# Rounding weight tiles in PSUM, and taking low parts from TensorE and ScalarE

**Profiler page.** The page is one execution under the profiler, slowest core; times in us unless marked ns, Lnnn a source line. Parts: engine busy times, 40 slices in busy tenths (PEclk is TensorE's granted clock), DMA queues, the critical chain, the costliest instruction groups (busy, mean ns, idle before and its releaser), DMA issues.

```text
span 873.3 us, 12207 instructions
## 1 busy us (share of the span) xinstructions
PE 768.7 (88%) x3816; PEld 586.8 (67%) x3824; DVE 608.5 (70%) x1102; ACT 442.2 (51%) x1083; POOL 330.1 (38%) x298
## 2 busy tenths in 40 slices
PE   2788887766676968999999999999999999999998
PEld 1566666552243556777787777877777877777775
DVE  5999879966888755765666756667656666656655
ACT  2645444442443446556555556655565656545520
POOL 2445456544766545233322333322333223224320
PEclk9799999887988989999999999999999999999999
DMA  8633233126000003310312202103103102000002
GB/s 295 207 121 109 92 114 113 49 87 203 0 1 1 1 28 82 109 37 14 108 25 61 59 24 84 48 12 84 48 12 108 36 0 61 13 1 1 1 1 96
DMA packets 52234, 55.60 MB, mean 64 GB/s; under 512 B 7576, under 2 KB 33304, under 8 KB 52192
## 3 DMA queue, kind: packets, MB, share of 16 engines
q1 hardware_dynamic: 52192, 55.09, 20.2%
HBM read 44.59 MB, written 10.49 MB: 63 GB/s over the span
## 4 chain that ended last, share of the span: by engine, by line
PE 56%; ACT 3%; DVE 2%; POOL 1%; issue 1%; DVEq 0%; ACTq 0%; POOLq 0%
PE c_q L170 6%; PE c_q L168 6%; PE c_q L169 6%; PE c_ot L1495 6%; PE c_o L168 6%; PE c_o L169 6%; PE c_o L170 6%; PE c_s L1482 6%; PE c_pt L1489 3%; ACT pr L1265 1%; POOL wo_lo L1250 1%; DVE nmax L1343 0%; ACT pT L1272 0%; DVE oT_lo L1354 0%; PE c_o L1609 0%
## 5 line engine op out<-in xcount | busy, mean ns | idle before, releaser
L1219 POOL TENSOR_TENSOR pn<-pr,rinv 128x512 f32<-128x512 f32 x64 | 66.6, 1040 | 335.8 <-DVE rinv L1350 335.8
L1265 ACT ACTIVATE pr<-sc_m,nmax 128x128 f32<-128x128 f32 x256 | 99.7, 391 | 111.8 <-DVE nmax L1345 111.8
L168 PE MATMUL c_o<-wo_hi,oT_hi 128*128 128x512 f32 x256 | 107.8, 421 | 3.3 <-DVE oT_lo L1354 3.3
L169 PE MATMUL c_o<-wo_lo,oT_hi 128*128 128x512 f32 x256 | 102.0, 398 | 0.0
L170 PE MATMUL c_o<-wo_hi,oT_lo 128*128 128x512 f32 x256 | 101.7, 397 | 0.0
L168 PE MATMUL c_q<-xT_hi,split 128*128 128x512 f32 x240 | 99.5, 415 | 0.0
L170 PE MATMUL c_q<-xT_hi,split 128*128 128x512 f32 x240 | 94.7, 395 | 0.0
L169 PE MATMUL c_q<-xT_lo,split 128*128 128x512 f32 x240 | 94.1, 392 | 0.0
L1482 PEld LDWEIGHTS c_s<-raw 128*128 128x128 f32 x512 | 67.4, 193 | 31.4 <-issue 31.3
L146 POOL TENSOR_TENSOR r_sin<-r_swap,tab 128x512 f32<-128x512 f32 x64 | 82.3, 1286 | 9.2 <-ACT r_swap L141 8.5
L151 DVE TENSOR_TENSOR r_cos<-c_q,tab 128x512 f32<-128x512 f32 x60 | 41.5, 691 | 62.9 <-ACT r_swap L141 62.9
(11 more groups left out here) (257 smaller groups left out, 1844.9 us busy)
## 6 DMA issues: line engine op xcount, KB each, us to landing
raw<-in_L_xattn_wq_dram SPq DMA_DIRECT2D x32, 256.0 KB, 4.6
wo_raw<-in_L_xattn_wo_dram SPq DMA_DIRECT2D x28, 256.0 KB, 2.7
kt_scratch<-k_rot SPq DMA_DIRECT2D x16, 256.0 KB, 2.1
v_scratch<-v_out SPq DMA_DIRECT2D x16, 256.0 KB, 2.3
raw<-kt_scratch SPq DMA_DIRECT2D x8, 512.0 KB, 3.7
raw<-v_scratch SPq DMA_DIRECT2D x8, 512.0 KB, 5.0
raw<-in_L_ffn_w_down_dram SPq DMA_DIRECT2D x8, 344.0 KB, 3.7
raw<-in_L_ffn_w_gate_dram SPq DMA_DIRECT2D x10, 256.0 KB, 4.2
```

The costliest lines, as they stand in the source:

```text
L168: pe.matmul(out_ap, lhs[0], rhs[0], start=start, stop=False)
L169: pe.matmul(out_ap, lhs[0], rhs[1], start=False, stop=False)
L1219: pool.tensor_tensor(pn[:, :, :], pr[:, :, :], rinv[:, :].unsqueeze(2).broadcast_to([P, R, S]), ALU.mult).then_inc(s_nrm, 1)
L1265: last = act.activation(pr[:, h, :], sc_m[:, h, :], ACT.Exp, bias=nmax[:, 1, h:h + 1], scale=L1_SCALE, accum_out=rsum[:, h:h + 1])
```

**Starting point.**

| | before |
|---|---|
| median of 3 runs | 876.67 us (873.44 to 877.1) |
| the profiled execution | 875.12 us, span 873.3 us |
| busy over the span: TensorE, VectorE, ScalarE, GpSimd | 88%, 70%, 51%, 38% |
| first stage, 0 to 200 us, busy: TensorE, VectorE, ScalarE, GpSimd | 140.15, 167.87, 91.05, 90.60 us |

**Task.**

```python
x = x + tanh(g_xattn[0]) * L0_xattn(ctx, ctx, layernorm(x))      # softmax(key @ query^T / 8, over keys) @ value
x = x + tanh(g_ffn[0]) * L0_ffn(layernorm(x), w_gate, w_up, w_down)
x = x + tanh(g_xattn[1]) * L1_xattn(layernorm(x), ctx, ctx, mask, wq, wk, wv, wo)   # 32 query heads, 8 KV heads, rope
x = x + tanh(g_ffn[1]) * L1_ffn(layernorm(x), ...)                # base matrix + sparsemax-routed LoRA

def quant_elem(x, mbits):                    # weights: mbits = 1 (values up to 6)
    e = max(floor(log2(max(abs(x), 2**-30))), 0)
    step = exp2(e - mbits)
    return clip(round(x / step) * step, -max_norm, max_norm)

def mx_quant(x, mbits):                      # blocks of 32 along the last dimension
    amax = max(abs(block))
    scale = exp2(floor(log2(amax)) - 2)
    return quant_elem(block / scale, mbits) * scale

def L0_ffn(x):                               # w_gate, w_up: 1376 x 512; w_down: 512 x 1376
    inter = silu(mx_quant(x, 3) @ mx_quant(w_gate, 1).T) * (mx_quant(x, 3) @ mx_quant(w_up, 1).T)
    return mx_quant(inter, 3) @ mx_quant(w_down, 1).T
```

**Patch.** The change rounds the weights in PSUM. VectorE puts the values onto the grid in place and stops there. TensorE transposes them as 128x128 blocks into a PSUM bank and adds the transposed, negated grid offset with a second product, so that the bank holds the rounded values. The scales of a tile are transposed by a small product, copied by ScalarE, spread over their blocks of 32 by products with a 0/1 matrix into a second bank, and copied by ScalarE into the place of the weights; VectorE then clips the bank and multiplies by that copy, in parts of 512 columns (two for a gate/up tile, three for a down tile). The raw tiles get five buffers in place of three.

Low parts of transposed activations (context, input of the first attention, output of the second stage) are formed by a product with minus the identity that subtracts the high part in PSUM, and ScalarE copies the remainder. The loads of the mask and the arithmetic on it move from the first stage to the second. The core of the diff:

```diff
+        def transposed(pe, bank_ap, src_ap):
+            for c in range(C):
+                last = pe.matmul(bank_ap[:, c * P:(c + 1) * P], src_ap[:, c * P:(c + 1) * P], ident, start=c == 0, stop=c == C - 1,
+                                 is_transpose=True)
+            return last
+        def less_high(pe, bank_ap, hi_ap):
+            return pe.matmul(bank_ap[:, :], minus[:, :], hi_ap, start=False, stop=True, skip_group_check=True)
...
...
# ScalarE
+                    def x_lo(b):
+                        act.wait_ge(s_xrem, b + 1)
+                        act.activation(xb_lo[:, :, :], by_chunk(bt[:, :]), ACT.Copy).then_inc(s_xlo, 1)
+                    def scales_back(t, p):
+                        if p >= parts(t):
+                            return
+                        act.wait_ge(s_wsT, part_no(t, p) + 1)
+                        dst, rest = part_dst(t, p), part_rest(t, p)
+                        last = act.activation(dst, part_src(t, p, b_ws), ACT.Copy)
...
                             act.activation(xb_hi[:, :, :], by_chunk(bt[:, :]), ACT.Copy).then_inc(s_xhi, 1)
+                        scales_back(t - 2, 0)
                         if 0 <= t - 2 < B:
                             b = t - 2
                             act.wait_ge(s_max, b + 1)
                             act.activation(sim_p[:, :], bs[:, 0:P], ACT.Exp, bias=sm[:, 1:2], scale=L0_SCALE,
...
...
# VectorE
-                        a = mark(dve.tensor_scalar(m, m, 1.5 * GRID, None, ALU.max))
-                        if t + 2 < NT:
-                            block_max(t + 2)
-                        return a
+                        return mark(dve.tensor_scalar(m, m, 1.5 * GRID, -1.0, ALU.max, ALU.mult))
...
-                        return mark(dve.scalar_tensor_tensor(u, u, -6.0, w_m[0:r, t % 2, 0:n], ALU.max, ALU.add))
-                    def off_grid(t, a):
...
+                        dve.scalar_tensor_tensor(u, u, -6.0, w_m[t % WB][0:r, 0:n], ALU.max, ALU.subtract).then_inc(s_won, 1)
+                    def to_weights(t, p):
+                        if p >= parts(t):
+                            return
+                        dve.wait_ge(s_wT, part_no(t, p) + 1)
+                        dve.wait_ge(s_wsTc, part_no(t, p) + 1)
+                        dst, rest = part_dst(t, p), part_rest(t, p)
+                        last = dve.scalar_tensor_tensor(dst, part_src(t, p, b_wq), 6.0, dst, ALU.min, ALU.mult)
...
                         if 0 <= w < NT:
                             a = grid(w)
+                        to_weights(t - 2, 0)
+                        if 0 <= w < NT - 2:
+                            block_max(w + 2)
                         if 0 <= b2 < B:
                             dve.wait_ge(s_sim, b2 + 1)
                             c = mark(dve.tensor_reduce(sm[:, 0:1], bs[:, 0:P], AX_X, ALU.max))
                         if 0 <= w < NT:
-                            a = onto_grid(w, a)
+                            onto_grid(w, a)
...
-                        if 0 <= w < NT:
-                            a = off_grid(w, a)
...
-                        if 0 <= w < NT:
-                            to_weights(w, a)
...
-                        if t < 2:
-                            for b in range(4 * t, 4 * t + 4):
-                                split_ctx_lo(b)
+                        to_weights(t - 2, 1)
...
-                        if 0 <= t - 1 < B:
-                            dve.wait_ge(s_xhi, t)
-                            dve.tensor_tensor(xb_lo[:, :, :], by_chunk(bt[:, :]), xb_hi[:, :, :].bitcast(F32),
-                                              ALU.subtract).then_inc(s_xlo, 1)
...
+                        to_weights(t - 2, 2)
...
...
# TensorE
+                        for o, i, n in part_chunks(t, p):
+                            last = pe.matmul(b_ws[0:n, o:o + r], w_spread[0:nb, i:i + n], w_sT[0:nb, t % 2, 0:r], start=True, stop=True)
+                        last.then_inc(s_wsT, 1)
+                        pe.wait_ge(s_won, t + 1)
+                        for o, i, n in part_chunks(t, p):
+                            cols = slice(i, i + n)
+                            pe.matmul(b_wq[0:n, o:o + r], w_x[t % RB][0:r, cols], ident[0:r, 0:r], start=True, stop=False,
+                                      is_transpose=True)
+                            last = pe.matmul(b_wq[0:n, o:o + r], w_m[t % WB][0:r, cols], ident16[0:r, 0:r], start=False, stop=True)
+                        last.then_inc(s_wT, 1)
...
+                            transposed(pe, bt, xn[:, :]).then_inc(s_xT, 1)
+                        transpose_weights(t - 2, 0)
                         if 0 <= u < UNITS:
...
+                        if 0 <= b1 < B:
+                            pe.wait_ge(s_xhi, b1 + 1)
+                            less_high(pe, bt, xb_hi[:, :, :]).then_inc(s_xrem, 1)
+                        transpose_weights(t - 2, 1)
                         if 0 <= b2 < B:
                             pe.wait_ge(s_pn, b2 + 1)
                             need(pe, s_res, b2)
                             pe.matmul(bo[:, :], sim_n[:, :], ctx_sb[:, b2, :], start=True, stop=True).then_inc(s_av, 1)
...
+                        transpose_weights(t - 2, 2)
+                        transpose_scales(t - 1)
```

More of the change, by code:

```diff
@@ L221, in build @@
         with ExitStack() as mid:
+            minus = alloc(mid, "minus", [P, P], F32R)
             wguT = alloc(mid, "wguT", [P, 2, C, INTER], BF16)
@@ L296, in build @@
                 w_raw = raw2
-                w_u = alloc(st, "w_u", [P, 2, WQ], F32)
-                w_m = alloc(st, "w_m", [P, 2, WQ], BF16)
-                w_q = alloc(st, "w_q", [P, 2, WQ], BF16)
+                WB = 3
+                RB = 5
+                w_more = alloc(st, "w_more", [P, RB - 3, WQ], F32)
+                w_x = [w_raw[:, i, :] for i in range(3)] + [w_more[:, i, :] for i in range(RB - 3)]
+                w_m = [buf[:, :] for buf in (alloc(st, "w_m0", [P, WQ], BF16), alloc(st, "w_m1", [P, WQ], BF16))]
+                w_m.append(mask_lim[:, :, :].rearrange("p b s -> p (b s)").bitcast(BF16)[:, 0:WQ])
                 NB = INTER // BLK
-                w_amax = alloc(st, "w_amax", [P, NB], F32)
                 w_s = alloc(st, "w_s", [P, 3, NB], F32)
                 w_rs = alloc(st, "w_rs", [P, 3, NB], F32)
+                w_s16 = alloc(st, "w_s16", [P, WB, NB], BF16)
+                w_sT = alloc(st, "w_sT", [NB, 2, P], BF16)
+                w_spread = alloc(st, "w_spread", [NB, INTER], BF16)
                 bk = bank(st, "a_bk", [P, 512], F32)
@@ L309, in build @@
                 bo = bank(st, "a_bo", [P, 512], F32)
-                bw = [bank(st, f"a_bw{i}", [P, 1024], BF16) for i in range(2)]
+                b_wq, b_ws = bank(st, "a_bwq", [P, 512], F32), bank(st, "a_bws", [P, 512], F32)
                 bc = bank(st, "a_bc", [P, 512], F32)
@@ L325, in build @@
                 s_kst, s_vst = sem("s_kst"), sem("s_vst")
-                s_xT, s_xhi, s_xlo = (sem(n) for n in ("s_xT", "s_xhi", "s_xlo"))
+                s_xT, s_xhi, s_xrem, s_xlo = (sem(n) for n in ("s_xT", "s_xhi", "s_xrem", "s_xlo"))
                 s_sim, s_max, s_exp, s_pn, s_av, s_res = (sem(n) for n in ("s_sim", "s_max", "s_exp", "s_pn", "s_av", "s_res"))
-                s_wraw = [sem(f"s_wraw{i}") for i in range(3)]
-                s_wsc, s_wu, s_wabs, s_wq, s_wT, s_wTc = (sem(n) for n in ("s_wsc", "s_wu", "s_wabs", "s_wq", "s_wT", "s_wTc"))
+                s_wraw = [sem(f"s_wraw{i}") for i in range(RB)]
+                s_wsc, s_wu, s_ws16, s_wabs, s_won, s_wsm, s_wsmc, s_wsT, s_wsTc, s_wT, s_wTc = (
+                    sem(n) for n in ("s_wsc", "s_wu", "s_ws16", "s_wabs", "s_won", "s_wsm", "s_wsmc", "s_wsT", "s_wsTc", "s_wT", "s_wTc"))
                 blk = st.enter_context(nc.Block())
@@ L357, in blocks_of, with parts, part_no, parts_done @@
                     return (2 * D if t < IC else INTER) // BLK
+                def parts(t):
+                    return 0 if not 0 <= t < NT else 2 if t < IC else 3
+                def part_no(t, p):
+                    return 2 * t + p if t < IC else 2 * IC + 3 * (t - IC) + p
+                def parts_done(t):
+                    return part_no(t, parts(t)) if t >= 0 else 0
+                def part_dst(t, p):
+                    if t < IC:
+                        return wguT[:, p, :, t * P:t * P + tile_rows(t)]
+                    return wdT[:, 4 * p:min(4 * p + 4, IC - 1), (t - IC) * P:(t - IC + 1) * P]
+                def part_rest(t, p):
+                    if t >= IC and 4 * p + 4 > IC - 1:
+                        return wdT[0:ILAST, IC - 1, (t - IC) * P:(t - IC + 1) * P]
+                def part_src(t, p, bank_ap):
+                    dst = part_dst(t, p)
+                    return by_chunk(bank_ap[:, :])[:, 0:dst.shape[1], 0:dst.shape[2]]
+                def part_chunks(t, p):
+                    if t < IC:
```

(100 more changed lines are left out.)

87 lines of the change are left out of this document (20 added, 67 removed).

**Forecast.** The prediction took VectorE's order, not its load, to bound the eight attention steps: 876.7 + 20 - 8 - 1 = 888 us, shaded to 885 because part of the wait may overlap; 8 times in 10 between 864 and 900 us.

**Outcome.** The edit cost 2.4% of the run time.

The changed kernel takes 897.12 us (median of 4 runs, 893.31 to 898.52), beside 875.99 us for the kernel before on the same chip: the ratio is 1.0239, with a 95% interval from 1.0197 to 1.0280. It is 21 us slower. The profiled execution has a span of 896.7 us, beside 873.3 us.

The account below looks back on a forecast made before the run.

Parts of the forecast that it names:

- the term for the attention steps: Eight attention steps, first stage: product with normalized scores starts about 7.3 us after the scores, not 5.05; 2.5 us per step, 20 us lost.
- TensorE's extra transposes fit into that wait: Attention steps: TensorE's added transposes fit into its wait for the product with the normalized scores, so no term of their own.
- 8 us won at the start: Start of the first stage: nine subtractions for low parts and one tile's two passes leave VectorE, 8 us won.
- Nothing in the later steps: Later first-stage steps: no gain, as a down tile's third pass waits for TensorE's transposes behind the value product.
- 1 us won in the second stage: Second stage: a gain of 1 us, taken off the forecast sum.

**Why the prediction was right in its direction and wrong in its size.**

The forecast was 885 us, slower by 8 to 9 us; measured were 897.1 us beside 876.0, slower by 21 us: inside the range of 864 to 900 us, but with more than twice the loss that was forecast. Two errors partly cancelled: the term for the attention steps was some 6 us too large, while the gain credited to the start and the nothing put for the later steps were together some 15 us too favourable. That the time lies inside the range is in part luck.

**The main cause was named, and a run shows it.** The forecast said that in the eight attention steps VectorE's new order puts the score maximum behind a weight pass that waits for ScalarE's copy of the scales, and behind the block maximum. With the score maximum put first again in the attention steps alone, and all else of the change left in, the kernel took 885.2 us in place of 897.1: 12 of the 21 us came back with VectorE's order, and the attention steps took 89.8 us in place of 101.3. From the end of the scores to the product with the normalized scores it was 5.55 us before the change, 7.25 us after, and 6.24 us with the order undone; the two steps in which TensorE's granted clock had been 0.88 became another 1.6 us shorter each behind the product.

The Trainium skill, page "Perfetto Trace Analysis", section "Tensor Engine Instruction (MATMUL, LD_WEIGHTS)", says that VectorE, ScalarE and GpSimd run strictly in their issue order. The trace agrees: the scores were there at 62.37 us, and their maximum, with all its operands ready, started at 66.77 us behind a pass that had idled for 2.82 us.

**The size of that term was too large, by its base.** The product was forecast 7.3 us after the scores, and it came at 7.25 us on average. But the 5.05 us of before were read from one of the shortest steps; the mean over eight steps was 5.55 us. The forecast also took 2.5 us per step where its own sum gave 2.25. So the term was 13.6 us (8 x 1.70) and not 20.

**"TensorE's extra transposes fit into that wait" held, but only because the wait was longer.** With the single-precision transposes of the weights left out and VectorE's order kept, the time did not move (898.0 us); with both altered, leaving them out was worth 6.4 us (892.9 to 886.4 us). With the order undone TensorE is busy 11.1 us of an 11.1 us step, so its added work is the second bound, right behind the first, and it is why undoing the order does not bring the attention steps quite back (89.8 us, 87.8 before, and 85.4 with both altered).

**The step that failed: "8 us won at the start".** The forecast credited VectorE's relief before the first scores, nine subtractions and two passes, and showed no row for what the first scores wait for. The path there runs through ScalarE, which splits context, keys and values one after the other, and the change put its new copies into that queue: the split of the keys started at 27.48 us in place of 25.71. The first scores ended 2.6 us later and not 8 us earlier, an error of some 11 us. With the low parts of the first stage formed by VectorE again, the first scores ended at 33.75 us in place of 36.67, so the new way of the low parts cost these 2.9 us; the kernel took 893.7 us, a difference to 897.1 that is not clear of the spread of the runs.

**"Nothing in the later steps" was 4.7 us short.** The forecast put the down tiles, with their three parts, at nothing. This stretch as a window, before and after (us of the stretch; busy us of TensorE, its weight loads, VectorE, ScalarE, GpSimd; TensorE's granted clock):

```profile
121.80:194.70 72.90, 54.47 (x268) 42.78 (x265) 65.19 (x70) 33.78 (x52) 39.44 (x24) 0.91 0.25 86
```

```profile
138.00:215.60 77.60, 67.38 (x403) 51.17 (x402) 50.52 (x79) 36.47 (x71) 33.95 (x25) 0.98 0.24 82
```

TensorE's waits in it (line, what it waited for: us in total, times, longest us), before and after:

```profile
PE a_bw L797 <- DVE w_q L648: 4.7, 2, 2.6
PE a_bw L797 <- ACT wguT L534: 4.4, 1, 4.4
PE a_bv L168 <- POOL split L441: 1.8, 1, 1.8
PE a_bw L792 <- ACT wguT L534: 1.4, 1, 1.4
PE a_bw L797 <- ACT wdT L543: 0.7, 1, 0.7
```

```profile
PE a_bws L797 <- ACT w_sT L629: 4.8, 4, 2.8
PE a_bws L797 <- DVE wdT L707: 4.0, 3, 2.3
PE a_bws L797 <- DVE wdT L705: 1.3, 1, 1.3
```

The waits did not grow: they were 13.0 us in total before and 10.1 after. TensorE's busy time grew by 12.9 us and its idle time fell by 8.2 us, so by this account its added work fitted into the idle time only in part, and the rest is the 4.7 us. No run confirms it: with the single-precision transposes of the weights left out the stretch still took 77.1 us, with TensorE idle for 13.3 us and its granted clock at 0.89. Moving the first pass of the last tile ahead took 1.4 us off the stretch and nothing that shows off the kernel. So the cause of the 4.7 us stays open. The stretch rose to 83.8 us when VectorE's order was changed there too. It rose to 80.4 us with the low parts on VectorE, where TensorE's idle time was the same 10.2 us and its granted clock 0.94 in place of 0.98.

**"1 us won in the second stage" was not seen.** The stage took 124.3 us before and 126.6 us after, both at a granted clock of 0.88 to 0.89; other profiles of the same changed stage range from 123.4 to 127.1 us, so whether it costs these 2 us is open.

**What to carry to other kernels.**

Where an engine works in a fixed order, ask of each operation put ahead of another what it waits for: a short pass (0.69 us) that waits for two other engines costs its wait to all that stands behind it, here 12 of 21 us, while the engine's busy time in these steps fell by a fifth (77.4 to 61.8 us). Before crediting an engine with relief, find in each stretch, the start above all, whose queue the path runs through, and count what the change adds to that one. Of two costs side by side the longer hides the shorter: taking away the shorter alone measured nothing here (898.0 us), and only the runs with and without the longer one (892.9 to 886.4 us) show both.

**What the runs showed of the hardware.**

Taking the single-precision transposes of the weights away from TensorE made the attention steps longer (101.3 to 103.8 us), because its granted clock was lowered in more of them. Two neighbouring steps of the changed kernel as windows (columns: us of the stretch; busy us of TensorE, its weight loads, VectorE, ScalarE, GpSimd; TensorE's granted clock), then two of the run without the transposes:

```profile
62.40:74.70 12.30, 11.25 (x69) 8.62 (x68) 7.78 (x16) 6.97 (x14) 4.80 (x5) 1.00 0.31 108
74.70:89.30 14.60, 12.91 (x69) 9.50 (x69) 8.70 (x22) 6.44 (x13) 7.63 (x9) 0.88 0.35 109
```

```profile
64.50:78.50 14.00, 11.95 (x64) 8.80 (x61) 8.42 (x19) 7.00 (x15) 5.28 (x5) 0.88 0.26 91
78.50:92.50 14.00, 11.96 (x64) 8.67 (x62) 8.09 (x18) 6.47 (x14) 5.64 (x6) 0.88 0.31 99
```

A step at 1.00 was at 2.4 GHz throughout; in one at 0.88 part of the time was at 1.2 GHz. In the changed kernel the two steps whose wait before the product was 1.69 us show 0.88 and took 14.6 us, those with waits near 1.05 us show 1.00 and took 12.3 us; with the transposes left out the waits were near 2.05 us and five steps in a row took 13.7 to 14.0 us. Before the change waits of 1.83 and 2.29 us were followed by no slow products, waits of 2.51 and 2.71 us were; with the low parts on VectorE again, of two waits of 1.97 us one was followed by slow products and the other not. So the length of the wait alone does not decide it. With VectorE's order undone there was no wait, and after the first step the clock stayed at 1.00 and the steps took 10.7 to 11.1 us.
